# Four output buffers for the sums of the expert stage, loads released by the sums, first four addresses read ahead

## What was changed

`finish` writes the sum to a buffer `ob[r]` of its own, four of them in `outT`, which the earlier stages no longer need there, and `store` reads it from there. The load of tile m waits for the sum of tile m-4 instead of its store; from the second round on, `finish` waits for the store that last read its `ob[r]`. The first round of `finish` is written out ahead of the loop. The count of `x4_done` begins at 4 instead of 2, so TensorE and GpSimd wait for the same sums as before by other numbers. SyncE reads the addresses of the first four tiles before it waits for the sorted rows, instead of one ahead of each load.

```diff
--- before.py
+++ after.py
@@ -258,6 +258,7 @@
     k.upper = k.y[:, 0:P]
     k.ones1 = k.y[:, P:2 * P]
     k.xb = [k.x[:, r * NPAD:r * NPAD + ROW] for r in range(XR)]
+    k.ob = [k.outT[:, r * D:(r + 1) * D] for r in range(XR)]
     k.zT = [k.yT, k.gt]
     k.zn = [k.h1bc[:, 0:D], k.h1bc[:, D:2 * D]]
 
@@ -593,10 +594,9 @@
                              min_val=0, max_val=PLACES - 1)
 
     sp.wait_ge(k.places_ready, 1)
-    for r in range(XR):
-        at = place(r)
-        if r == 0:
-            sp.wait_ge(k.sorted, 16 * NT)
+    firsts = [place(r) for r in range(XR)]
+    sp.wait_ge(k.sorted, 16 * NT)
+    for r, at in enumerate(firsts):
         sp.dma_start(k.xb[r], k.zs_d[bass.ds(at * P, P), :]).then_inc(k.loaded[r], 16)
     sp.wait_ge(k.rounds_ready, 1)
     rounds = sp.value_load(k.rounds[0:1, 0:1], min_val=FEWEST, max_val=ROUNDS)
@@ -606,7 +606,7 @@
     def load(q, tiles):
         for r in range(tiles):
             at = place(q * XR + r)
-            sp.wait_ge(k.stored[r], q * 16)
+            sp.wait_ge(k.x4_done, q * XR + r + 1)
             sp.dma_start(k.xb[r], k.zs_d[bass.ds(at * P, P), :]).then_inc(k.loaded[r], 16)
 
     with sp.Fori(1, full) as q:
@@ -747,10 +747,10 @@
 
     def store(m, r):
 
-        pool.wait_ge(k.x4_done, m + 3)
+        pool.wait_ge(k.x4_done, m + XR + 1)
         pool.sem_inc(k.x4_seen, 1)
         pool.indirect_dma_start(out=k.out_d, out_offset=bass.IndirectOffsetOnAxis(ap=k.oid[r], axis=0),
-                                in_=k.xb[r][:, 0:D], in_offset=None, bounds_check=N - 1,
+                                in_=k.ob[r], in_offset=None, bounds_check=N - 1,
                                 oob_is_err=False).then_inc(k.stored[r], 16)
 
     pool.wait_ge(k.rounds_ready, 1)
@@ -1711,26 +1711,30 @@
     dve.tensor_scalar(k.last_full, k.fullf, -1.0, None, ALU.add)
     dve.drain().then_inc(k.rounds_ready, 1)
 
-    def finish(m, r):
-
+    def finish(m, r, use):
+
+        if use is not None:
+            dve.wait_ge(k.stored[r], use * 16)
         dve.wait_ge(k.e_ready, m + 1)
         dve.tensor_scalar(k.oid[r], k.xb[r][:, D + 2:ROW], -1.0, ID0, ALU.mult, ALU.add)
-        dve.tensor_tensor(k.xb[r][:, 0:D], k.xb[r][:, 0:D], k.tr[r % 2][:, :], ALU.add)
+        dve.tensor_tensor(k.ob[r], k.xb[r][:, 0:D], k.tr[r % 2][:, :], ALU.add)
         dve.drain().then_inc(k.x4_done, 1)
 
-    dve.sem_inc(k.x4_done, 2)
+    dve.sem_inc(k.x4_done, XR)
     for r in range(2):
         dve.wait_ge(k.loaded[r], 16)
         dve.tensor_scalar(k.zn[r], k.xb[r][:, 0:D], k.xb[r][:, D:D + 1], k.xb[r][:, D + 1:D + 2], ALU.mult,
                           ALU.add).then_inc(k.zn_ready, 1)
     rounds = dve.value_load(k.rounds[0:1, 0:1], min_val=FEWEST, max_val=ROUNDS)
     full = dve.value_load(k.rounds[0:1, 1:2], min_val=FEWEST - 1, max_val=ROUNDS - 1)
-    with dve.Fori(0, full) as q:
+    for r in range(XR):
+        finish(r, r, None)
+    with dve.Fori(1, full) as q:
         for r in range(XR):
-            finish(q * XR + r, r)
+            finish(q * XR + r, r, q)
     with dve.Fori(full, rounds) as q:
         for r in range(XR // 2):
-            finish(q * XR + r, r)
+            finish(q * XR + r, r, q)
 
 
 
@@ -2150,7 +2154,7 @@
     def expert(m, r):
 
         pe.wait_ge(k.zT_done, m + 1)
-        pe.wait_ge(k.x4_done, m + 1)
+        pe.wait_ge(k.x4_done, m + XR - 1)
         b = pe.value_load(k.bini[0:1, bass.ds(m, 1)], min_val=0, max_val=BINS - 1)
         for f in range(FT):
             ins = pe.matmul(k.tr[r % 2][:, :], k.zT[r % 2][:, f * P:(f + 1) * P],
```

## What the kernel has to compute

```python
def _layernorm(x, axis=-1, eps=1e-05):
    ...
    return (x - m) / jnp.sqrt(v + eps)

def _L1_ffn_ref(x, W):
    BINS = jnp.array([-1.5, -1.0, -0.5, 0.0, 0.5, 1.0, 1.5], dtype=jnp.float32)
    N_BINS = BINS.shape[0] + 1
    y = x[..., 0]
    mem = jnp.sum(y[..., None] > BINS, axis=-1)
    ...
    out = jnp.zeros((B * T, W.shape[-1]), dtype=x.dtype)
    for k in range(N_BINS):
        sel = (memf == k)[:, None].astype(x.dtype)
        out = out + sel * (xf @ W[k])
    return out.reshape(B, T, W.shape[-1])
...
x = x + _L0_gnn_ref(_layernorm(x, axis=-1), edge_index, ...)
x = x + _L0_ffn_ref(_layernorm(x, axis=-1)[None], ...)[0]
x = x + _L1_gnn_ref(_layernorm(x, axis=-1), L1_gnn_W, L1_gnn_b, src, dst)
x = x + _L1_ffn_ref(_layernorm(x, axis=-1)[None], L1_ffn_W)[0]
return x
```

## Where the time went without the edit

| what | value |
|---|---|
| median of 3 executions | 1286.26 us |
| span of the profiled execution | 1286.2 us |
| TensorE busy, share of the span | 1129.0 us (88%) |
| VectorE busy, share of the span | 870.7 us (68%) |
| expert matmuls (112) begin | 1219.90 us |
| last expert matmul ends | about 1281.1 us |
| TensorE busy from 1227.8 to 1247.2 us, 19.40 us | 16.29 us |
| TensorE busy from 1247.2 to 1272.0 us, 24.80 us | 23.48 us |
| granted clock from 1219.9 to 1281.2 us (1.00 is full) | 1.00 |

### Its profile

One profiled execution on the slowest core, in us unless ns is written; L12 is line 12 of the kernel. 1 busy time (PEld: TensorE's weight loads), 2 busy tenths in 40 slices (PEclk: granted clock), 3 DMA queues, 4 the chain that ended last, 5 costly groups with the idle time before them and its releaser, 6 DMA issues.

```text
span 1286.2 us, 15238 instructions
## 1 busy us (share of the span) xinstructions
PE 1129.0 (88%) x3704; PEld 589.7 (46%) x3705; DVE 870.7 (68%) x2785; ACT 426.2 (33%) x1051; POOL 679.0 (53%) x758
## 2 busy tenths in 40 slices
PE   5989996498989889999998989879989888989797
PEld 2578894244434343444443444434434333434443
DVE  7757766476878766868786678768769665464511
ACT  2321125232433423424324324324424333241121
POOL 2100015655466666666666666656666666577322
PEclk9989998699989988999899999999999998989899
DMA  9930021988799999999999999999999999995522
GB/s 329 408 152 2 2 99 51 345 291 316 287 356 363 355 367 367 337 377 347 356 365 356 363 367 344 369 356 352 350 367 361 373 358 355 371 347 199 209 88 74
DMA packets 108663, 380.48 MB, mean 296 GB/s; under 512 B 11946, under 2 KB 12624, under 8 KB 108452
## 3 DMA queue, kind: packets, MB, share of 16 engines
q0 software_dynamic: 92352, 334.49, 70.0%
q1 hardware_dynamic: 16228, 45.04, 9.5%
HBM read 352.14 MB, written 28.46 MB: 296 GB/s over the span
## 4 chain that ended last, share of the span: by engine, by line
PE 53%; DVE 17%; issue 12%; POOL 6%; another core or an unknown queue 5%; DVEq 3%; DMA 2%; ACT 1%; SPq 0%; POOLq 0%; ACTq 0%
PE tr L2064 26%; DVE big L1507 6%; PE acc L1845 6%; POOL big L696 4%; PE acc L1956 4%; PE acc L1915 3%; PE tr L2156 3%; PE acc L1776 2%; PE acc L1926 2%; PE tr L1948 2%; DVE AT L1507 2%; DVE topi L1373 1%; PE acc L1799 1%; POOL AT L696 1%
## 5 line engine op out<-in xcount | busy, mean ns | idle before, releaser
L696 POOL DMA_INDIRECT big<-in_wdu,idx x504 | 476.5, 945 | 283.1 <-issue 131.7
L2064 PE MATMUL tr<-big,back 128*128 128x512 f32 x1008 | 486.5, 619 | 65.8 <-issue 40.8
L1507 DVE CUSTOM_DVE_ANT_0 big<-big,acc,prob 128x512 f32<-128x512 f32 x504 | 350.4, 740 | 15.7 <-DMA big<-in_wdu,idx 10.0
L2064 PEld LDWEIGHTS tr<-big,back 128*128 128x128 f32 x1008 | 191.0, 196 | 315.5 <-issue 279.6
L1021 ACT ACTIVATE back<-ident,inner 128x128 f32<-128x128 f32 x576 | 195.8, 394 | 378.9 <-DVE inner L1507 127.9
L696 POOL DMA_INDIRECT AT<-in_wdu,idx x124 | 116.4, 939 | 70.2 <-issue 32.3
L2064 PE MATMUL tr<-AT,back 128*128 128x512 f32 x248 | 122.5, 627 | 10.6 <-issue 10.0
L1956 PE MATMUL acc<-front 128*128 128x512 f32 x188 | 93.6, 622 | 9.5 <-issue 9.3
L1845 PE MATMUL acc<-AT,big 128*128 128x256 f32 (+1 forms) x400 | 91.2, 379 | 0.0
L1507 DVE CUSTOM_DVE_ANT_0 AT<-AT,acc,prob 128x512 f32<-128x512 f32 x124 | 86.5, 740 | 3.4 <-issue 3.4
L1915 PEld LDWEIGHTS acc<-front 128*128 128x128 f32 x640 | 79.6, 198 | 19.7 <-issue 17.3
(11 more groups left out here) (326 smaller groups left out, 1075.3 us busy)
## 6 DMA issues: line engine op xcount, KB each, us to landing
sorted_rows<-big SPq DMA_DIRECT2D x33, 640.0 KB, 18.7
big<-in_we SPq DMA_DIRECT2D x8, 1024.0 KB, 13.9
big<-in_wdu,idx POOLq DMA_INDIRECT x504
x<-sorted_rows SPq DMA_DIRECT2D x14, 257.5 KB, 2.7
x<-in_x SPq DMA_DIRECT2D x1, 2304.0 KB
big<-in_xt SPq DMA_DIRECT2D x2, 1024.0 KB, 8.7
front<-in_wq SPq DMA_DIRECT2D x1, 2048.0 KB, 7.9
AT<-in_wdu,idx POOLq DMA_INDIRECT x124
```

The source lines that it names most:

```text
L696: pool.indirect_dma_start(out=k.slot[r * GS + s], out_offset=None, in_=k.wdu_d, in_offset=bass.IndirectOffsetOnAxis(ap=k.idx[i % 2][:, j:j ...
L1507: ins = dve.tensor_tensor_reduce(out=row, in0=row, in1=k.Y[i % 2] if i < NT - 1 else k.Yh[j // WIDTH], scale=k.prob[:, (i % 2) * HK + j:(i ...
L2064: ins = pe.matmul(k.O[i % 2], k.diag[:, c:c + P], row, start=(g == 0 and s == 0), stop=(g == groups_of(i) - 1 and s == GS - 1))
```

## On the chip

Change in run time: -0.48%.

The changed kernel takes 1280.7 us (median of 8 executions, 1277.93 to 1282.78), the kernel before 1286.36 us beside it (8 executions, 1284.54 to 1289.64). The ratio is 0.9952, with a 95% interval of 0.9935 to 0.9969: 4.0 to 8.4 us less of 1286.36 us. A later measurement of the same two kernels gave 0.9954 (0.9938 to 0.9971; medians 1284.0 and 1289.47 us).

The account below looks back on a forecast made before the run. TensorE was the engine to feed, held up by buffers that came back too late; 5.8 us from the loop and 0.3 us from the addresses, less 0.1 us for uneven steps, took 1286.26 to 1280.3 us, range 1279.2 to 1282.0 us.

Parts of the forecast that it names:

- the store held the buffer on the path: Expert stage, before: tile 0's store holds its buffer 3.75 us, delaying the next load; without it the load starts 4.6 us earlier.
- loads beside stores would not hurt: Expert-stage loads overlapping stores stay off the path; the slower case, three times 2.69 us per load, gave 1289 us.
- VectorE's new wait for an old store: In the expert stage, VectorE's added wait should stay off the path; a store gets about 15 us before its buffer is rewritten.
- the loop's term: Expert matmuls of tiles 1 to 11: ten steps fall from 44.47 us to 38.7 us when fed, so 5.8 us go.
- uneven steps: An allowance of 0.1 us in the forecast sum for steps of unequal length.
- The step that failed: Ahead of the expert stage: reading addresses ahead brings the second load 0.7 us earlier, counted as 0.3 us.

## Review

### Why the prediction was right about the loop and wrong about the addresses

The kernel went from 1286.36 to 1280.7 us, and the main cause is the store's latency taken out of the loop of each buffer. With everything else of the change kept and the loads waiting for the stores again, the kernel took 1277.98 us beside 1277.13 us of the kernel before (ratio 1.0006, 0.9988 to 1.0023), and the stretch of the expert matmuls went back from 55.07 to 61.04 us (61.23 us before). With the change whole, that stretch was 55.07 and 55.05 us in two traces, and the kernel took 0.9952 and 0.9954 of the time before.

- That the store held the buffer on the path: right. The chain of waits of before runs from a store of 3.75 us through a load of 2.69 us to the matmuls that begin at 1234.11 us; after, it has neither, and TensorE is busy for all of the 37.9 us from 1223.8 to 1261.7 us.
- That loads beside stores would not hurt: right. The ten loads of later tiles landed in 2.4 to 2.9 us (median 2.6), against 2.5 to 2.7 us (median 2.6) before, and stores in 2.1 to 3.7 us (median 2.7) in both. VectorE's new wait for an old store never came last: in the stage it waited for TensorE and for the first two loads alone. The Trainium skill, "DMA: Bandwidth & Descriptors", section "Anatomy of one DMA — SWDGE (gpsimd) path", puts a fixed cost of about 2.0 us on a DMA that GpSimd issues, as it issues the stores here, most of it the confirmation that the last byte has landed, plus the bytes at 436 GB/s. An estimate by that page for a store of 256 KB is 2.6 us. With that the median of 2.7 us agrees, and by that rule most of a wait for a store's landing does not depend on its size; how much of a landing here is confirmation, no run shows.
- The size of the loop's term: 5.8 us less 0.1 us for uneven steps was forecast, 6.16 us measured in the traces. Ten steps from tile 1 to tile 11 were priced at 3.87 us each, 38.7 us. The last of them is shorter, since no transposes stand between the matmuls of tiles 10 and 11: they run as one group of 16 in 6.87 us, and the ten steps take about 38.3 us. The rest is the 0.1 us, since no uneven step was left.
- The step that failed: reading four addresses ahead was to bring the first matmuls 0.3 us earlier. In the trace of the changed kernel they came 0.89 us later, counted from the first scatter of sorted rows. Only the interval between the first two loads was counted, which did shrink, from 1.15 to 0.58 us; that the first load now stands behind all four reads was not. In the trace after, the reads run from 1207.11 to 1209.66 us, 2.55 us, while the sorted rows should have landed near 1208.5 us (they landed 14.54 us after the first scatter before; this is an estimate, since the landing is not seen in the trace after). The first load left 16.38 us after the first scatter instead of 14.72 us. With the four reads put alone on the kernel before it left at 16.35 us, with two reads ahead of the wait at 14.85 us, and with the changed loop but the old order of reads at 14.66 us: the reads are the cause. The Trainium skill, "DMA: Bandwidth & Descriptors", section "Latency and other measured facts", gives about 600 ns as the floor of such a read (`tensor_load`); 2.55 us for four, 0.64 us each, agrees.
- What that delay costs depends on something else that stands before the first tile: TensorE's dummy matmuls, 18 whose result nobody reads, run while it waits for the first tiles. Where they ended early (17.45 to 19.07 us after the first scatter) and the load came last, four reads ahead gave 21.94 and 21.98 us to the first expert matmul, and the old order 21.05 and 20.85 us, about 1 us, with one trace for each. Where they ended near 20.1 us, it was 22.21 against 22.16 us, nothing. Measured side by side, the kernels with and without the reads ahead took 1284.0 and 1283.7 us.

The total lay 0.4 us from the forecast, and that is in part luck. In the traces the loop gave about 0.5 us more than forecast (6.16 against 5.7 us), and the addresses cost 0.9 us where 0.3 us was to be gained, so the stretches come to 5.27 us less where 6.0 us was forecast. The medians differ by 5.66 us, but their interval runs from 4.0 to 8.4 us, so they can settle neither of the two misses.

### What to carry to other kernels

A buffer that is loaded, updated in place and stored is held through the landing of its store; when the engine that computes idles once a round, let the result go to a buffer of its own and release the load by the compute, and see in the chain of waits that the store has left it. Reading scalars ahead of a wait can pay only as long as the reads fit into that wait, and no run here gained by it; count the reads that come ahead of the first use, not only those that no longer come between the later ones. And judge a change of some 5 us in 1286 by the stretch that it touches: the two spans differed by 10.2 us, and half of it was elsewhere.

### What the runs showed of the hardware

- The granted clock rose back from 0.50 (1.2 GHz) to 1.00 (2.4 GHz) at different times for the same instructions: by about 13 us after the first scatter of sorted rows in one trace, past 15 us in another. The same 18 dummy matmuls then took 9.65 or 10.93 us, and that decided which of two paths set the start of the stage.
- After 2.34 us without matmuls and a short group of transposes, the granted clock fell to 0.50 under the next matmuls, which took 5.39 us instead of 3.69 us, with the four address reads put alone on the kernel before. Dummy matmuls that ended before the data came did not keep the clock up here.
- After four address reads in a row, 0.45 us of issue (time with nothing waited for) stood just ahead of the first load, in the changed kernel and with the reads put alone on the kernel before; with one read ahead it was 0.04 us. What fills it was not found.
